# Keys in front of a chunk replaced by 136 fixed directions, and attention ordered by token half

**Profile.** How to read it: one execution, slowest core, us unless ns; L and a number is a source line. 1 busy time by engine, 2 the same in 40 slices (tenths; PEclk the granted TensorE clock), 3 DMA queues, 4 the chain that set the end, 5 groups by cost and what they waited for, 6 DMA issues and landing times.

```text
span 803.2 us, 12358 instructions
## 1 busy us (share of the span) xinstructions
PE 753.5 (94%) x4083; PEld 388.4 (48%) x4083; DVE 489.6 (61%) x1965; ACT 423.4 (53%) x623; POOL 153.8 (19%) x335
## 2 busy tenths in 40 slices
PE   8896899999999989899999989899999968999998
PEld 7452333354433445232334333454684767568467
DVE  6732965533888314499999899667899884031001
ACT  1245778756877666787777787645303210440320
POOL 3220342241232111221322233020010010200200
PEclk8998999999999999899999999999999979999999
DMA  5483233360342220134530332153431241101001
GB/s 182 142 229 140 81 105 119 105 171 6 127 158 104 63 75 21 36 93 130 171 119 9 97 102 42 26 114 85 78 56 22 38 72 21 13 1 39 14 13 40
DMA packets 57130, 65.48 MB, mean 82 GB/s; under 512 B 21279, under 2 KB 36307, under 8 KB 57067
## 3 DMA queue, kind: packets, MB, share of 16 engines
q1 hardware_dynamic: 49643, 54.20, 22.9%
q0 software_dynamic: 5344, 8.39, 5.7%
q10 hardware_dynamic: 2080, 2.10, 0.8%
HBM read 37.17 MB, written 27.50 MB: 81 GB/s over the span
## 4 chain that ended last, share of the span: by engine, by line
PE 55%; DVE 27%; DMA 7%; ACT 4%; issue 4%; SPq 3%; DVEq 0%; ACTq 0%
PE psO L1353 12%; PE psS L1336 11%; PE psW L1533 8%; PE psS L1523 7%; PE psW L1407 5%; DVE FOLD L1093 4%; DVE FOLD L1035 4%; PE psW L1430 4%; PE psW L1414 3%; ACT ARENA L898 2%; DMA dist<-ARENA 2%; DMA qk_parts<-ARENA 2%; SPq L638 2%; DVE FOLD L1091 2%; DVE FOLD L1033 2%
## 5 line engine op out<-in xcount | busy, mean ns | idle before, releaser
L898 ACT ACTIVATE ARENA<-psS 128x1024 f32<-128x1024 f32 (+3 forms) x384 | 299.4, 811 | 89.7 <-PE psS L1336 87.4
L1336 PE MATMUL psS<-ARENA 96*128 96x512 bf16 (+3 forms) x768 | 186.9, 333 | 16.9 <-ACT ARENA L898 15.8
L805 POOL TENSOR_SCALAR_AFFINE_SELECT ARENA<-ARENA 128x256 f32<-128x256 f32 x256 | 112.1, 442 | 364.4 <-ACT ARENA L898 362.4
L1353 PE MATMUL psO<-ARENA 128*32 128x512 f32 (+3 forms) x1536 | 166.9, 507 | 0.8 <-ACT ARENA L903 0.8
L1336 PEld LDWEIGHTS psS<-ARENA 96*128 96x128 bf16 x768 | 56.4, 98 | 194.3 <-ACT ARENA L898 113.7
L1533 PE MATMUL psW<-W2E,ARENA 128*128 128x256 f32 x512 | 111.8, 379 | 1.8 <-DVE X L1207 1.4
L1533 PEld LDWEIGHTS psW<-W2E,ARENA 128*128 128x128 f32 x512 | 96.7, 189 | 17.5 <-DVE X L1207 1.8
L963 ACT ACTIVATE ARENA<-psS,BEFF 128x512 f32<-128x512 f32 x64 | 43.6, 687 | 89.7 <-PE psS L1523 89.7
L1407 PE MATMUL psW<-XX,ARENA 128*128 128x512 f32 x128 | 66.5, 620 | 2.7 <-DVE ARENA L1195 2.7
L1353 PEld LDWEIGHTS psO<-ARENA 128*32 128x32 f32 x1536 | 30.5, 108 | 63.1 <-issue 44.6
L1523 PE MATMUL psS<-XX,MIXA 128*128 128x512 f32 x128 | 56.2, 593 | 0.7 <-ACT XX L918 0.7
(11 more groups left out here) (151 smaller groups left out, 796.9 us busy)
## 6 DMA issues: line engine op xcount, KB each, us to landing
ARENA<-qk_parts SPq DMA_DIRECT2D x192, 128.0 KB, 2.7
qk_parts<-ARENA SPq DMA_DIRECT2D x16, 768.0 KB, 3.6
X<-in_x POOLq DMA_DIRECT2D x3, 1024.0 KB, 7.8
dist<-ARENA SPq DMA_DIRECT2D x1, 2560.0 KB, 8.1
MORE<-dist SPq DMA_DIRECT2D x16, 160.0 KB, 2.2
out<-X ACTq DMA_DIRECT2D x2, 1024.0 KB, 4.9
out<-BIAS POOLq DMA_DIRECT2D x2, 1024.0 KB, 10.0
out<-ARENA POOLq DMA_DIRECT2D x8, 256.0 KB, 4.4
```

The costliest lines, as they stand in the source:

```text
L805: pool.affine_select(out=blk, in_=blk, compare_op=ALU.is_ge, fill=0.0, base=0, pattern=[[0, 2], [1, P]], channel_multiplier=-1).then_inc(s ...
L898: nc.scalar.activation(A[:, (2 * G + a) % A_PAIRS, :, 0:N], psS[:, a, :, 0:N], ACT.Square).then_inc(s_sq, 1)
L1336: ins = nc.tensor.matmul(psS[:, a, j, 0:N], KST[0:STACK, g % 2, 2 * a + j, kt * P:(kt + 1) * P], QST[0:STACK, g % 2, 2 * a + j, q0:q0 + N] ...
L1353: ins = nc.tensor.matmul(psO[32 * j:32 * j + 32, o % 2, q0 - qc * HALF:q0 - qc * HALF + N], V1[:, kt, GH * g + j], A[:, (2 * G + j // 2) % ...
```

**Old kernel.**

- median of 3 runs: 801.24 us (800.71 to 804.25)
- profiled execution: 803.2 us (span)
- TensorE busy: 753.5 us (94%)
- VectorE busy: 489.6 us (61%)
- ScalarE busy: 423.4 us (53%)
- GpSimd busy: 153.8 us (19%)
- chain that ended last: PE 55%, DVE 27%, DMA 7%, ACT 4%, issue 4%

**Computes.**

```python
phi(x) = (x[..., :, None] * x[..., None, :]).reshape(f * f)     # f = 16
# chunk by chunk, 64 tokens each
inter_o = einsum('bhcf,bhfd->bhcd', phi(q), S)
inter_z = einsum('bhcf,bhf->bhc', phi(q), z)
A = einsum('bhcf,bhsf->bhcs', q, k) ** 2 * tril
o = (inter_o + A @ v) / (inter_z + A.sum(-1) + EPS)[..., None]
S = S + einsum('bhcf,bhcd->bhfd', phi(k), v)
z = z + phi(k).sum(2)
```

**Patch.** Queries and keys meet directly only within a chunk of 256 tokens. For the keys in front of it the queries are multiplied by 128 fixed directions (16 single features, 112 sums of two features at a distance of 1 to 7), squared, and multiplied by coefficients; eight more directions (features 8 apart) come from a unit of their own. The coefficients are formed from the keys: transposed to tokens on TensorE (`ktok`), copied by ScalarE, summed by VectorE, turned to 136 features by GpSimd (`phi`), multiplied with the values (`state`), added up over chunks, and transposed back (`turn_c`, `turn_e`). A sequence has 24 steps: for each half and group two of kind "own" and one of kind "past". Queries, keys and their stacks move in halves through a ring of three, and the fill between the steps is ordered anew. The number of buffers for squared scores falls from 5 to 4.

```diff
-LEAD, LAST, AHEAD, SOON, ASIDE = 6, 9, 4, 4, 1
+LEAD, LAST, AHEAD, SOON, ASIDE = 9, 8, 4, 4, 1
+CHUNK = 256
...
-A_PAIRS = 5
+A_PAIRS = 4
+PHI_OPS = 6
...
-    return [(g, qc, kt) for g in range(NG) for qc in range(L // HALF) for kt in range((qc + 1) * HALF // P)]
+    out = []
+    for qc in range(L // HALF):
+        chunks = range(qc * CPH, (qc + 1) * CPH)
+        for g in range(NG):
+            out += [(g, qc, "own", (c,)) for c in chunks] + [(g, qc, "past", tuple(c for c in chunks if c))]
+    return out
...
+            def phi(b, c, g):
+
+                unit, m = phi_of[b, c, g], g // GM
+                pool.wait_ge(s_free[bank("ktok", b, c, m)], made("ktok", b, c, m))
+                pool.wait_ge(s_ksum, ktok_of[b, c, m] + 1)
...
+                pool.tensor_tensor(out=out[:, :, :, 0:HD], in0=k[:, :, :, 0:HD], in1=sums, op=ALU.subtract).then_inc(s_phi, 1)
+                for t in range(TPC):
...
+                    pool.tensor_tensor(out=out[:, t, :, HD:MAIN].rearrange("p h (d i) -> p h d i", i=HD), in0=near, in1=far, op=ALU.mult).then_inc(s_phi, 1)
+                pool.tensor_tensor(out=out[:, :, :, MAIN:FEAT], in0=k[:, :, :, 0:EXTRA], in1=k[:, :, :, EXTRA:HD], op=ALU.mult).then_inc(s_phi, 1)
+                pool.wait_ge(s_phi, done + 1)
+                pool.tensor_tensor(out=out[:, :, :, 0:HD], in0=out[:, :, :, 0:HD], in1=k[:, :, :, 0:HD], op=ALU.add).then_inc(s_phi, 1)
+                pool.wait_ge(s_phi, done + PHI_OPS - 1)
+                pool.tensor_tensor(out=out[:, :, :, 0:HD], in0=out[:, :, :, 0:HD], in1=k[:, :, :, 0:HD], op=ALU.mult).then_inc(s_phi, 1)
...
+                    if what == "own":
+                        for kt, col, q0, N in blocks:
+                            ins = nc.tensor.matmul(psS[:, a, j, col:col + N], keys[:, 2 * a + j, kt * P - h0:(kt + 1) * P - h0],
+                                                   queries[:, 2 * a + j, q0 - h0:q0 - h0 + N], start=True, stop=True)
+                    else:
+                        q0, N = blocks[0][2], widths[n]
+                        ins = nc.tensor.matmul(psS[:, a, j, 0:N], PICKS[0:STACK], queries[:, 2 * a + j, q0 - h0:q0 - h0 + N], start=True, stop=True)
...
+                    for c, col, q0, N in blocks_of(steps[n]):
+                        for j in range(GH):
+                            nc.tensor.matmul(sums[32 * j:32 * j + VW, q0 - h0:q0 - h0 + N], CT[:, c, GH * g + j],
+                                             A[:, (2 * G + j // 2) % A_PAIRS, j % 2, col:col + N], start=False, stop=False)
+                    group = slice(32 * g, 32 * g + 32)
+                    for c, col, q0, N in blocks_of(steps[n]):
+                        for j in range(GH):
+                            ins = nc.tensor.matmul(sums[32 * j:32 * j + VW, q0 - h0:q0 - h0 + N], CE[group, c, 32 * j:32 * j + VW],
+                                                   EX[group, q0 - CHUNK:q0 - CHUNK + N], start=False, stop=c == chunks[-1] - 1)
...
+                elif kind == "state":
+                    _, b, c, g = u
+                    unit = phi_of[b, c, g]
+                    pe.wait_ge(s_phi, PHI_OPS * (unit + 1))
+                    pe.wait_ge(s_free[bank("value", b, c)], made("value", b, c))
+                    for t in range(TPC):
+                        for j in range(GH):
+                            ins = nc.tensor.matmul(W[32 * j:32 * j + VW, 0:FEAT], V1[:, TPC * c + t, GH * g + j], PHI[:, unit % 2, t, j],
+                                                   start=t == 0, stop=t == TPC - 1)
```

More of the change, by code:

```diff
@@ L44 @@
 SUMMED = 2 * TT // 2
-LEAD, LAST, AHEAD, SOON, ASIDE = 6, 9, 4, 4, 1
+LEAD, LAST, AHEAD, SOON, ASIDE = 9, 8, 4, 4, 1
+CHUNK = 256
+CPH, TPC = HALF // CHUNK, CHUNK // P
+STATES = L // CHUNK - 1
+ROUND = CPH + 1
+MAIN, EXTRA = P, HD // 2
+FEAT = MAIN + EXTRA
+KEPT = HD + EXTRA
+VW = HD + 1
+RINGS = 3
+GM = NG // 2
 PARTS = 3
@@ L61, with blocks_of, width_of @@
 PAIR, WAYS, LANES = 2, 2, 128
-A_PAIRS = 5
+A_PAIRS = 4
+PHI_OPS = 6
 FILL = 32 * T * CB // P
 def attention_steps():
-    return [(g, qc, kt) for g in range(NG) for qc in range(L // HALF) for kt in range((qc + 1) * HALF // P)]
+    out = []
[4 more added lines that the diff above has]
+    return out
+def blocks_of(step):
+    g, qc, what, chunks = step
+    if what == "past":
+        return [(c - 1, (c - chunks[0]) * CHUNK, c * CHUNK, CHUNK) for c in chunks]
+    out, col = [], 0
+    for kt in range(chunks[0] * TPC, (chunks[0] + 1) * TPC):
+        n = (chunks[0] + 1) * CHUNK - kt * P
+        out.append((kt, col, kt * P, n))
+        col += n
+    return out
+def width_of(step):
+    return sum(n for _, _, _, n in blocks_of(step))
 def norm_units(kind, b, gap=0):
@@ L94, in half_parts, with blend @@
     return part(first), part(1 - first)
[L97 to L109, removed]
+def blend(units, others):
+    size = lambda u: SIZE.get(u[0], 0) + 1
+    total, done, out, left = sum(size(u) for u in units), 0, [], list(others)
+    for u in units:
+        out.append(u)
+        done += size(u)
+        upto = len(others) * done // total
+        while len(others) - len(left) < upto:
+            out.append(left.pop(0))
+    return out + left
 def woven(parts, fill, weight=None):
@@ L142 @@
 SIZE = dict(qk=17, value=17, wo=17, dist=30, turn_x=8, turn_s=8, turn_f=6, along=9, up=5, w1=5, down=9, chain=5, coef=9, context=2, order=2, w_exp=5,
+            ktok=4, state=6, turn_c=6, turn_e=3, extra=8, phi=0, mixe=0,
             mix=3, bias=4, stats=3, variance=2, root=1, rstd=1, normal=3, pause=4)
-VECTOR = dict(qk=18, wo=7, along=7, stats=8, variance=12, rstd=2, normal=8, forward=8, backward=8, moves=12, meet=65, half=0)
+VECTOR = dict(qk=18, ktok=4, state=3, wo=7, along=7, stats=8, variance=12, rstd=2, normal=8, forward=8, backward=8, moves=12, meet=65, half=0)
 def in_halves(units):
@@ L217, in make_plan @@
[L217 to L230, removed]
@@ L231, in make_plan @@
-    steps = steps_of(0)
[L232 to L239, removed]
@@ L240, in make_plan @@
-    steps, hb = steps_of(1), half_back(1, 0)
-    plan += flat(spread(steps[:-8], fill, {**value_due(1), **wo_due(0)}))
-    plan += flat(with_values(spread(steps[-8:-1], hb[:5] + [("turn_s", 0, 2), ("turn_s", 0, 3)] + hb[5:6] + [("pause",)] * 2 + [("dist", 0, 1)] + hb[6:]), 2))
+    two = lambda a, b: flat([x, y] for x, y in zip(a, b))
+    turns = lambda b, h: [("turn_x", b, 2 * h + k) for k in range(2)]
+    qk = lambda b, h: [("qk", b, 4 * h + i) for i in range(4)]
+    values = lambda b, h: [("value", b, 2 * h + i) for i in range(2)]
@@ new lines, in make_plan, with half @@
+    ktok = lambda b, c: [("ktok", b, c, m) for m in range(2)]
+    phi = lambda b, c, g: [("phi", b, c, g)]
+    state = lambda b, c, g: [("state", b, c, g)]
+    turn_c = lambda b, c: [("turn_c", b, c), ("turn_e", b, c)]
+    def half(kind, b, h):
+        tiles, i, j = (kind, b, TT // 2 * h, TT // 2 * (h + 1)), 2 * h, 2 * h + 1
+        return [("stats", kind, b, i), ("stats", kind, b, j), ("variance",) + tiles, ("root",) + tiles, ("rstd",) + tiles,
+                ("normal", kind, b, i), ("normal", kind, b, j)]
@@ new lines, in student, with first_fill @@
+    def student(b, h):
+        return half("student", b, h) + [("turn_s", b, 2 * h), ("turn_s", b, 2 * h + 1), ("dist", b, h)]
+    def first_fill(b):
+        t, q, v, k = turns(b, 1), qk(b, 1), values(b, 1), ktok(b, 2)
+        w, s = (wo(b - 1)[2:], student(b - 1, 1)) if b else ([], [])
+        x = half("x", b + 1, 0) if b + 1 < B else []
+        now = flat(state(b, 1, g) + (phi(b, 1, g + 2) if g < 2 else []) for g in range(NG)) + [("mixe", b, 1)] if b == 0 else []
+        return (t + q[:1] + w[:1] + now[:2] + q[1:2] + w[1:] + now[2:4] + s[:3] + q[2:3] + now[4:5] + s[3:4] + q[3:] + now[5:] + k[:1] + phi(b, 2, 0)
+                + phi(b, 2, 1) + s[4:7] + v[:1] + turn_c(b, 1) + k[1:] + s[7:9] + v[1:] + state(b, 2, 0) + phi(b, 2, 2) + s[9:] + x[:2]
+                + state(b, 2, 1) + phi(b, 2, 3) + x[2:4] + [("extra", b, 1)] + state(b, 2, 2) + x[4:] + state(b, 2, 3) + [("mixe", b, 2)]
+                + [("pause",)] * 2 + turn_c(b, 2))
@@ new lines, in second_fill @@
+    def second_fill(b):
+        n = b + 1
+        t, q, v, k0, k1, x = turns(n, 0), qk(n, 0), values(n, 0), ktok(n, 0), ktok(n, 1), half("x", n, 1)
+        w, s = wo(b)[:2], student(b, 0)
+        return (t + q[:2] + w[:1] + k0[:1] + phi(n, 0, 0) + phi(n, 0, 1) + w[1:] + q[2:3] + s[:3] + q[3:] + s[3:4] + v[:1] + k0[1:] + s[4:7]
+                + state(n, 0, 0) + phi(n, 0, 2) + v[1:] + state(n, 0, 1) + phi(n, 0, 3) + k1[:1] + s[7:9] + [("extra", n, 0)] + state(n, 0, 2) + s[9:]
+                + state(n, 0, 3) + [("mixe", n, 0)] + phi(n, 1, 0) + k1[1:] + x[:3] + turn_c(n, 0) + phi(n, 1, 1) + x[3:4] + state(n, 1, 0) + phi(n, 1, 2)
+                + x[4:] + state(n, 1, 1) + phi(n, 1, 3) + [("pause",)] + state(n, 1, 2) + [("pause",)] + state(n, 1, 3) + [("mixe", n, 1)])
@@ new lines, in make_plan @@
```

(82 more changed lines are left out.)

378 lines of the change are left out of this document (233 added, 145 removed).

**Effect.** The edit cost 13.6% of the run time.

The changed kernel took 910.47 us (909.57 to 915.16) beside 800.98 us for the kernel before on the same chip: a ratio of 1.136, 95% interval 1.132 to 1.140. It is 109 us slower, and the profiled execution has a span of 907.9 us beside 803.2 us.

A forecast was written before the change was run, and what follows sets the result against it. The prediction took TensorE to bound the attention, with VectorE close behind: 801 us less 28 net matmul time, less 10 for shorter waits and earlier scores, plus 8 for chain stalls gave 771 us, between 745 and 803.

The forecast's parts named there:

- so the sum is TensorE's: In the attention, TensorE sets the pace, busy 40.00 and 38.41 of 40 us, so its matmul time decides the kernel's time.
- close behind: In the last two batches of the attention, VectorE nearly sets the pace too, at 37.04 of 40 us.
- The sum on TensorE: TensorE's matmuls: scores save 62 us, products save 37 us, new work adds 71 us; net 28 us less.
- scores 62 us less: Scores, 186.9 us before, cover half the columns: own blocks 87 us, fixed directions about 38 us; 62 us saved.
- products 37 us less: Products, 166.9 us before, cover half the columns: own chunks 69 us, the past 61 us; 37 us saved.
- 71 us of new work: New on TensorE: 48 state units 42 us, 108 transposes 15 us, extra directions about 14 us; 71 us in all.
- The new chain, put at 8 us of stalls: Key transpose, copy, VectorE key sum, GpSimd features, state: some stalls where VectorE lags, 8 us added.
- The rival named in the forecast: GpSimd features delay masks; 48 units each hold TensorE 1.2 us; near 820 us with late key sums; slower overall 0.17.
- the 3.5 us of the forecast: On GpSimd, a feature unit of 1,344 elements takes at least 2.3 us, nearer 3.5 us with six dependent steps.
- The 10 us for shorter waits and an earlier start: TensorE waits less for ScalarE's squares, and first scores need only half of the tokens; together 10 us saved.
- Half of the squares: Squares on ScalarE halve from 384 instructions to 192, so TensorE's waits for ScalarE shrink.

**Why the prediction was wrong.**

The forecast was 771 us, and faster. The kernel became 109 us slower (910.47 beside 800.98 us).

**The main cause.** The attention lost its overlap with VectorE. TensorE's busy time fell by 28 us (753.5 to 725.1), but its idle time rose by 133 us (50 to 183): by 57 us ahead of the first alignment, by 67 us beside it and by 8 us between it and the second. With the first alignment moved behind the attention in both kernels the change cost only 34 us (958.1 beside 923.75). By subtraction the other 75 of the 109 us are lost overlap: running the alignment beside the attention, and not behind it, saved 118 us in the kernel before and 43 us in the changed one. Beside the alignment VectorE is busy 174 of 197 us and TensorE 121, where it was 153 and 159 of 168. One wait shows how it happens: beside the alignment TensorE stood idle 36 us, in three waits, until VectorE had added an earlier state to the sum over chunks; with the alignment moved apart that wait was 3 us.

**The step that failed: "so the sum is TensorE's".** The forecast added up TensorE's matmul time and let the kernel's time follow it. That was right for the kernel before, where TensorE was busy 40 of 40 us in one stretch and 38 in another. It did not hold for the kernel that the change makes. The forecast saw VectorE at 37 of 40 us in the later stretch and called it close behind, but took the saved matmul time off the end in full.

**The sum on TensorE** (scores 62 us less, products 37 us less, 71 us of new work, 28 us less in all) was no reason. Scores fell by 82 us (186.9 to 104.5) and products by 43 (166.9 to 123.4). Of the new work the states cost 36.5 us where 42 were forecast, the transposes 22.0 where 15 were, and the extra directions 6.1 where 14 were. That makes some 61 us less, so it is luck that the busy time fell by just the 28 us of the forecast. Part of the difference is old work that took longer: output and value projection, unchanged, took 37.1 and 36.9 us in place of 31.4 each, at a mean granted clock of 0.90 in place of 0.98.

**The new chain, put at 8 us of stalls,** was mis-sized: in front of the states alone TensorE stood idle 75.8 us. The losses that follow are against the kernel before, timed beside each run. With the features cut to one operation of 8 elements in each unit the loss fell from 109 to 59 us (863.15 us). With the features made in full and only the waits between GpSimd and TensorE over them gone, it fell to 92 us (896.73 us). By subtraction the difference, some 34 us, is GpSimd's work itself and what else waits for it. VectorE was busy 42 us more with that work (557.7 beside 516.3): its normalisation of 256 elements, median 408 ns, took up to 1,182 ns, and 619 at most in the kernel before. Leaving out VectorE's own part of the chain gave a loss of 92 us (896.13 us), and leaving out both parts 54 us (858.65 us). So the chain is worth about half of the 109 us. This half and the 75 us of lost overlap are two views of the same loss and do not add up; no run moved the alignment apart with the chain's work left out.

The Trainium skill, "SBUF — State Buffer", section "Who interferes with whom", says that VectorE and GpSimd share a pair of ports under an exclusive lock, and that an operation of VectorE takes part in it in a two-port mode, or with two inputs in SBUF against a GpSimd operation that reads SBUF. The trace agrees: the alignment's tensor_tensor, with two inputs, rose from 406 to 992 ns at the longest, and took 204 ns at most with the alignment moved away from GpSimd's work, while the statistics, with one input, stayed at 428 ns at the longest. The normalisation has one large input and was slowed too; no run shows in which mode it ran.

**The rival named in the forecast,** features on GpSimd that hold up masks and states until the kernel ends near 820 us, had the right engine and mostly the wrong way. Its sum does not come out as written: 48 units at 1.2 us are 58 us, which puts 771 us at 829 before any late key sums. A unit of features took 3.80 us, near the 3.5 us of the forecast. But matmuls of products waited only 2.8 us for masks in all, and the states' wait for features was worth 17 us; what the rival lacked is that GpSimd's work slows VectorE.

**The 10 us for shorter waits and an earlier start** came, and were lost in the idle time elsewhere. TensorE's idle time in front of scores fell from 16.9 to 4.1 us, and the first squares ran at 50.0 us in place of 53.7. Half of the squares went, as forecast (299.4 to 145.0 us).

**The window,** the part of the attention that runs beside the alignment, holds 28% of the squares in the changed plan and 39% in the old one. In the kernel before, narrowing it to 29% cost 29 us with no operation changed (834.55 us). Widening it to 38% in the changed kernel took 15 us off the loss (900.64 us): VectorE was nearly full there, and the alignment grew from 197 to 230 us. With the chain's work left out, widening took off 18 us (842.5 us).

**What stays open.** With the chain's work out and the window wide, 37 us remain (842.5 us). Idle time then stands in front of many groups, 23 us before the output projection, 22 before the states, 16 before queries and keys, mostly ended by ScalarE or VectorE. That fewer matmuls are left to cover these short chains is argued from those rows; no run isolated it. The order by halves and the four buffers for squared scores in place of five were not tested alone either; in the changed kernel TensorE stood idle only 4.1 us in front of scores and 3.6 us in front of products, so the buffers can hardly be a large direct cost.

**What to carry to other kernels.**

When an engine is full, ask which other engine's work it hides, and how long that one runs alone: here the matmul time that was cut gave nothing back where VectorE was nearly as full, and the work that the cut added to VectorE cost time. Moving small operations to an idle GpSimd was not free, because VectorE ran beside it and its operations took longer. A plan with fixed numbers of steps at its ends has to be measured again when the steps change size: the share of work beside the longest serial chain is a number to watch, here worth 15 to 29 us.

**What the runs showed of the hardware.**

A unit of features on GpSimd took 2 x 1.026 + 0.492 + 0.467 + 0.410 + 0.382 = 3.80 us for 1,344 elements; the four small operations of 64 to 128 elements cost 1.75 us and the two of 448 together 2.05 us. By an estimate from the line through 128 (0.456 us on average) and 448 elements, some 0.2 us of an operation do not depend on its size. Masks point the same way: 442 ns for 256 elements, 701 ns for 512, so merging two of them saved 21%.

A state of 16 instructions took 0.66 us at a granted clock of 1.00, and 1.11 us at 0.50 after TensorE had stood idle 3.94 us; 0.50 is the lower of the clock's two levels (1.2 of 2.4 GHz). The granted clock over the alignment was 0.79, and 0.97 in the kernel before; where TensorE did nothing beside an alignment run apart it was 0.50. The Trainium skill, "TensorE: Matmul & The Clock Gate", Part 1, has the half clock as the state of an idle array; these rows agree.
